# Handing the context over transposed, and a new order of the batches around it

### What does this kernel compute?

```python
def attention(query, key, value):              # Wq, Wk, Wv, Wo: 256 x 256
    q, k, v = query @ Wq.T, key @ Wk.T, value @ Wv.T    # 16 heads of 16
    attn = softmax(einsum('bhqd,bhkd->bhqk', q, k) * scale)
    return einsum('bhqk,bhkd->bhqd', attn, v) @ Wo.T + bo

def ffn(hidden):                               # rows of 256, 8 experts
    xf = layernorm(hidden) * ln_w + ln_b
    logits = xf @ router_w
    top_idx, top_score = argmax(logits), sigmoid(max(logits))
    for e, (g, u, d) in enumerate(experts):
        xe = xf * where(top_idx == e, top_score, 0)
        routed += silu(xe @ g) * (xe @ u) @ d
    shared = silu(xf @ sh_gate) * (xf @ sh_up) @ sh_down
    return hidden + routed + shared

x = x + tanh(g_xattn) * attention(layernorm(x), ctx, ctx)    # ctx: 16 x 375 x 256
x = x + tanh(g_ffn) * ffn(layernorm(x))
```

### What was edited?

The context is transposed on the host, so that its width is the partition axis when it is loaded; the transposes on TensorE go, and ScalarE and VectorE round and subtract from SBUF. Within a batch the output product, the value products (now in two halves), the turning of the maxima and VectorE's list stand in another order. A stack's queries are loaded ahead of its keys. The shared weights are loaded in two portions, between and behind the stacks of the last two batches, and the cleared rows after them. The last batch is written out by itself, with the turning and routing of the groups 0 and 1 between its scores; in the shared layer the router works two groups ahead, the ranks are taken within group 2, and buffers of the feed-forward part lie elsewhere in SBUF. The diff, cut to its core:

```diff
         s1 = ExitStack()
-        cin = [sb(f"cin{p}", [P, 3, D], scope=s1) for p in range(2)]
+        cin = [sb(f"cin{p}", [P, KC, NK], scope=s1) for p in range(2)]
...
         def _(sp):
             def load_ctx(b, p):
-                src = ctx[bass.ds(b, 1)]
-                sp.dma_start(cin[p][:, 0:2, :], src[:, 0:256, :].rearrange("a (c p) d -> p (a c) d", p=P))\
+                sp.dma_start(cin[p][:, :, :], ctx[bass.ds(b, 1)].rearrange("a (k p) n -> p (a k) n", p=P))\
                     .then_inc(cin_in[p], 16)
-                sp.dma_start(cin[p][0:NK - 256, 2, :], src[:, 256:NK, :].rearrange("a p d -> (a p) d"))\
-                    .then_inc(cin_in[p], 16)
             def load_ctx_after(b, p):
-                sp.wait_ge(ct_done, 2 * b - 2)
+                sp.wait_ge(ct_lo, 2 * b - 2)
                 load_ctx(b, p)
...
                     .then_inc(q_in[p][hh], 16)
             def load_stack(b, p, hh):
+                sp.wait_ge(sc_done, 6 * b - 12 + 3 * hh + 3)
+                load_queries(b, p, hh)
                 load_keys(b, p, hh)
-                load_queries(b, p, hh)
             def store_queries(g):
                 expert(i - 1)
                 batch(2 * i + 1, 1)
                 clear_rows(CLEARED * i, CLEARED)
+            batch(B - 4, 0)
+            for dst, w in ((rw_raw, router_w), (sg_raw, sh_gate)):
+                weight(dst[:, :, :], w).then_inc(sh_in, 16)
+            batch(B - 3, 1)
+            for dst, w in ((su_raw, sh_up), (sd, sh_down)):
+                weight(dst[:, :, :], w).then_inc(sh_in, 16)
             clear_rows(CLEARED * (B // 2 - 2), TILES - CLEARED * (B // 2 - 2))
-            for dst, w in ((sg_raw, sh_gate), (su_raw, sh_up), (sd, sh_down), (rw_raw, router_w)):
-                weight(dst[:, :, :], w).then_inc(sh_in, 16)
-            for b in range(B - 4, B):
-                batch(b, b % 2)
             for e in range(B // 2 - 3, E):
                 expert(e)
...
             out_rows = resid_dram.rearrange("(b s) d -> s b d", s=S)
-            for g in range(G):
+            def store_rows(g):
                 sp.wait_ge(y_ok, 2 * g + 2)
                 sp.dma_start(out_rows[:, GB * g:GB * g + GB, :], xall[:, GB * g:GB * g + GB, :]).then_inc(resid_out, 16)
...
                 need(sp, who_ok, t - 2)
                 sp.dma_start(xs[p][:, :], xs_dram[bass.ds(t * P, P), :]).then_inc(xs_in[p], 16)
+            for g in range(G - 1):
+                store_rows(g)
             sp.wait_ge(scat, 16 * B)
             for p in range(SLOTS):
                 load_rows(p, p)
+            store_rows(G - 1)
             with sp.Fori(1, TILES // SLOTS) as i:
                 for p in range(SLOTS):
...
             turn_weight(0, b0)
-            def turn_ctx(b, p, i, k):
-                if k == 0:
-                    pe.wait_ge(cin_in[p], 32 * i + 32)
-                need(pe, (v_a, v_v)[k], b - 1)
-                for c, (k0, n) in enumerate(KEY_CHUNKS):
...
                 scores(b, p, 1, 0)
                 maxima(8, 9)
+                if not first:
+                    output(b - 1, 2 * b + 2)
+                maxima(10, 11)
+                scores(b, p, 1, 1)
+                if nxt:
+                    project_v(b + 1, 1 - p, (2,), keys + 1)
+                maxima(12, 13)
                 if nxt:
                     turn_max(b + 1, 1 - p, 0)
-                    project_v(b + 1, 1 - p, (2,), keys + 1)
-                scores(b, p, 1, 1)
-                maxima(10, 11)
-                if not first:
-                    output(b - 1, 2 * b + 3 if nxt else 2 * B)
-                maxima(12, 13)
-                if exists(b + 3):
-                    turn_ctx(b + 3, 1 - p, i + 1 + p, 0)
+                values(b, p, 0, (0,))
                 scores(b, p, 1, 2)
                 maxima(14, 15)
-                if exists(b + 3):
-                    turn_ctx(b + 3, 1 - p, i + 1 + p, 1)
-                values(b, p, 0)
+                values(b, p, 0, (1,))
             pe.wait_ge(woT_ok, 2)
             max_scores(0, 0, (0, 1))
...
                 nc.tensor.matmul(b2[:, B * E:(B + 1) * E], ones[:, :], before[:, B, :], start=True, stop=True)\
                     .then_inc(rank_done, 1)
-            def group(g, last=False):
-                router_steps = {} if last else {g_lead(g) + n: step for n, step in
-                                                enumerate((turn_xf, router_logits, turn_logits))}
-                for f in range(FC):
+            def group(g):
+                ahead = g + 2 < G
+                gate_up(g, 0)
+                if g == 0:
+                    pe.wait_ge(turned_ok, B)
+                if g == 2:
+                    ranks()
+                for f in range(1, FC):
                     gate_up(g, f)
-                    if f in router_steps:
-                        router_steps[f](g + 1)
-                if g == G - 2:
-                    ranks()
+                    if g == 0 and f == 1:
+                        output(B - 1, 2 * B)
+                if ahead:
+                    turn_xf(g + 2)
                 down(g, 0)
+                if ahead:
+                    router_logits(g + 2)
                 down(g, 1)
-            pe.wait_ge(exp_ok, 6 * B)
-            pe.wait_ge(red, H * B)
-            turn_xf(0)
-            pe.wait_ge(sh_in, 64)
-            pe.wait_ge(sw_lo, 3)
-            router_logits(0)
-            output(B - 1, 2 * B)
-            turn_logits(0)
-            pe.wait_ge(turned_ok, B)
+                if ahead:
+                    turn_logits(g + 2)
+            last = B - 1
+            scores(last, 1, 0, 0)
+            turn_max(last, 1, 1)
+            values(last - 1, 0, 1)
             pe.wait_ge(v_a, B)
             pe.wait_ge(v_v, B)
+            turn_xf(0)
+            scores(last, 1, 0, 1)
+            scores(last, 1, 0, 2)
+            pe.wait_ge(red, H * B)
+            pe.wait_ge(sw_lo, 1)
+            router_logits(0)
+            scores(last, 1, 1, 0)
+            output(last - 1, 2 * B)
+            turn_logits(0)
+            scores(last, 1, 1, 1)
+            turn_xf(1)
+            scores(last, 1, 1, 2)
+            values(last, 1, 0)
+            router_logits(1)
+            values(last, 1, 1)
+            turn_logits(1)
+            pe.wait_ge(sw_lo, 3)
             pe.wait_ge(const_ok, 4)
             for g in range(G):
-                group(g, last=(g == G - 1))
+                group(g)
...
             put_weight(0, wkT[:, 0], b0, 1)
             def round_ctx(b, p, k):
-                act.wait_ge(ct_done, 2 * b + k + 1)
+                if k == 0:
+                    act.wait_ge(cin_in[p], 8 * (b - p) + 16)
                 need(act, vmm, 2 * b - 2)
-                copy(ctxT[p][:, 0, k, 0:NK], (b4, b5)[k][:, 0:NK]).then_inc(ct_hi, 1)
+                copy(ctxT[p][:, 0, k, 0:NK], cin[p][:, k, :]).then_inc(ct_hi, 1)
             def first_part(b, o):
...
                     second_part(b + 2, 0)
                     first_part(b + 2, 1)
                 exps(b, 0, 2)
-                if exists(b + 2):
-                    second_part(b + 2, 1)
                 if nxt:
                     put_values(b + 1, 1 - p)
                 exps(b, 1, 0)
+                if exists(b + 2):
+                    second_part(b + 2, 1)
+                exps(b, 1, 1)
                 if nxt:
                     put_max(b + 1, 1 - p, 0)
-                exps(b, 1, 1)
                 if exists(b + 3):
                     round_ctx(b + 3, 1 - p, 0)
...
-                    top_score(g + 1)
+                if g + 2 < G:
+                    round_xf(g + 2)
+            last = B - 1
+            exps(last, 0, 0)
+            put_max(last, 1, 1)
+            act.wait_ge(sh_in, 64)
+            act.wait_ge(vmm, 2 * B)
+            for o in range(2):
+                act.wait_ge(k_out[o], 16 * B)
+            round_shared(rw_hi, rw_raw)
+            exps(last, 0, 1)
             round_xf(0)
+            exps(last, 0, 2)
+            round_shared(sg_hi, sg_raw)
+            exps(last, 1, 0)
+            act.wait_ge(pv_done, 2 * B - 2)
+            round_shared(su_hi, su_raw)
+            exps(last, 1, 1)
             top_score(0)
+            round_xf(1)
+            exps(last, 1, 2)
             for g in range(G):
-                group(g, last=(g == G - 1))
+                group(g)
...
                         need(ve, vmm, 2 * b - 2)
-                    nc.vector.tensor_tensor(ctxT[p][:, 1, k, 0:NK], (b4, b5)[k][:, 0:NK], ctxT[p][:, 0, k, 0:NK],
+                    nc.vector.tensor_tensor(ctxT[p][:, 1, k, 0:NK], cin[p][:, k, :], ctxT[p][:, 0, k, 0:NK],
                                             ALU.subtract).then_inc(ct_lo, 1)
...
             def batch(b, p, first=False):
                 nxt = exists(b + 1)
                 if nxt:
-                    maxima(b + 1, (0, 1))
+                    maxima(b + 1, (0, 1, 2, 3))
                 if not first:
```

(234 more changed lines are left out.)

48 lines of the change are left out of this document (21 added, 27 removed).

### What did one profiled run look like?

One profiled execution on the slowest core, in us unless ns is written; L12 is line 12 of the kernel. 1 busy time (PEld: TensorE's weight loads), 2 busy tenths in 40 slices (PEclk: granted clock), 3 DMA queues, 4 the chain that ended last, 5 costly groups with the idle time before them and its releaser, 6 DMA issues. The chain is left out here.

```text
span 545.4 us, 13428 instructions
## 1 busy us (share of the span) xinstructions
PE 481.0 (88%) x4548; PEld 390.5 (72%) x4549; DVE 380.6 (70%) x859; ACT 267.6 (49%) x409; POOL 164.5 (30%) x169
## 2 busy tenths in 40 slices
PE   5675789999999999999959877899996899999993
PEld 5442577877778877788838655788885688888882
DVE  6893578777787887887846756877553578777761
ACT  3341556665566655666625542311212466666650
POOL 7350201111011110111101441452355144544542
PEclk9999599999999999999989987999999799999998
DMA  8969587698886989978983900720134112212200
GB/s 225 217 185 235 192 168 174 136 218 169 184 211 164 217 178 196 200 171 216 236 192 81 288 22 1 276 66 2 34 94 120 49 48 79 62 57 83 68 21 0
DMA packets 79459, 75.42 MB, mean 138 GB/s; under 512 B 31083, under 2 KB 70336, under 8 KB 79426
## 3 DMA queue, kind: packets, MB, share of 16 engines
q1 hardware_dynamic: 76642, 69.46, 53.0%
q0 software_dynamic: 2784, 5.52, 3.2%
HBM read 52.53 MB, written 23.91 MB: 140 GB/s over the span
## 5 line engine op out<-in xcount | busy, mean ns | idle before, releaser
L1268 DVE TENSOR_REDUCE negmax<-single 112x1 f32<-112x375 f32 x256 | 126.7, 536 | 15.9 <-PE single L590 14.3
L995 ACT ACTIVATE pT<-pair 128x896 f32<-128x896 f32 (+1 forms) x96 | 88.0, 916 | 38.5 <-PE pair L613 38.5
L590 PE MATMUL single<-kst,qst 96*112 96x375 bf16 x256 | 71.3, 346 | 24.7 <-DVE negmax L1268 11.1
L1711 POOL TENSOR_TENSOR scaled<-turned,rec 128x448 f32<-128x448 f32 x16 | 15.1, 942 | 179.2 <-DVE rec L1286 179.2
L613 PE MATMUL pair<-qst,kst 98*128 98x112 bf16 x768 | 55.9, 217 | 5.2 <-ACT pT L995 3.1
L590 PEld LDWEIGHTS single<-kst,qst 96*112 96x112 bf16 x256 | 28.5, 131 | 43.7 <-DVE negmax L1268 21.8
L613 PEld LDWEIGHTS pair<-qst,kst 98*128 98x128 bf16 x768 | 42.2, 100 | 15.8 <-issue 9.4
L509 PE MATMUL single<-ctxT,wkT 128*128 128x376 f32 x192 | 44.5, 372 | 2.9 <-ACT ctxT L901 1.7
L631 PE MATMUL single<-pT,vst 128*17 128x112 f32 (+1 forms) x1536 | 46.6, 264 | 0.0
L1764 POOL DMA_INDIRECT out<-resid,who x21 | 30.3, 1445 | 47.9 <-DVE resid L1576 45.7
L521 PE MATMUL single<-wvT,ctxT 128*128 128x256 f32 (+1 forms) x288 | 42.8, 293 | 0.0
(11 more groups left out here) (176 smaller groups left out, 919.4 us busy)
## 6 DMA issues: line engine op xcount, KB each, us to landing
k_parts_dram<-kp SPq DMA_DIRECT2D x32, 281.2 KB, 3.5
kst<-k_parts_dram SPq DMA_DIRECT2D x32, 281.2 KB, 4.3
kst<-k_parts_dram SPq DMA_DIRECT2D x32, 187.5 KB, 4.7
qst<-q_parts_dram SPq DMA_DIRECT2D x30, 168.0 KB, 5.4
cin<-in_ctx SPq DMA_DIRECT2D x16, 256.0 KB
eu<-in_L_ffn_up_w SPq DMA_DIRECT2D x8, 512.0 KB, 6.4
ed<-in_L_ffn_down_w SPq DMA_DIRECT2D x8, 512.0 KB, 7.5
eg<-in_L_ffn_gate_w SPq DMA_DIRECT2D x8, 512.0 KB, 6.9
```

The source lines that it names most:

```text
L590: nc.tensor.matmul((b2, b3)[h % 2][0:S, 0:NK], qst[p][0:ROWS, h * S:(h + 1) * S], kst[p][0:ROWS, h * NK:(h + 1) * NK], start=True, stop=Tr ...
L995: nc.scalar.activation(pT[hh][0:n, c, :].rearrange("p (a n) -> p a n", a=2), pair[0:n, :].rearrange("p (a n) -> p a n", a=2)[:, :, 0:4 * S ...
L1268: nc.vector.tensor_reduce(negmax[:, h:h + 1], (b2, b3)[h % 2][0:S, 0:NK], AX.X, ALU.max, negate=True).then_inc(red, 1)
```

### How fast was the old version?

| what | before |
|---|---|
| time, median of 3 runs | 551.07 us (543.82 to 554.05) |
| the profiled execution's own time | 547.12 us |
| its span | 545.4 us |
| TensorE busy | 481.0 us (88%) |
| TensorE weight loads | 390.5 us (72%) |
| VectorE busy | 380.6 us (70%) |
| ScalarE busy | 267.6 us (49%) |
| GpSimd busy | 164.5 us (30%) |
| mean granted clock of TensorE | 0.962 |

### Faster or slower?

Change in run time: +9.7%.

| | before | after |
|---|---|---|
| time, median of 4 runs each | 548.19 us (543.82 to 554.05) | 599.96 us (597.46 to 600.63) |
| ratio to before | | 1.0966 (95% interval 1.0883 to 1.1049) |
| span of the profiled execution | 545.4 us | 598.4 us |
| TensorE busy | 481.0 us (88%) | 497.1 us (83%) |
| VectorE busy | 380.6 us (70%) | 382.3 us (64%) |

What follows compares the result with a forecast made beforehand. The prediction took TensorE to set the pace in the attention stage. Its terms, 10 + 2 + 7 + 5 + 5 = 29 us off 551, gave 522 us, with a range of 507 to 538 us.

Steps and rivals of the forecast that it cites:

- TensorE sets the pace in the batches: Attention loop: TensorE, busy 19.49 of 20 us, sets the pace; removing context transposes saves 0.9 us a batch, about 10 us.
- The stall ahead of batch 14: Before batch 14's maxima: TensorE's 6.54 us wait for the queued key and query stack mostly goes, counted as 7 us.
- The 2 us counted for the prologue: Prologue: the two contexts turned there no longer need transposing, 2 us added to the gain.
- The passage into the shared layer: From attention into the shared FFN: turning and routing groups 0 and 1 fill the last batch's gaps, 5 of 9 us.
- The scatter: From 399.09 us until the first sorted tile lands at 423.31: ranks taken a group's length earlier gain 5 us.
- The prediction's own way to slower: Transfers near their limit hold the loop's old pace and TensorE stalls at the passage: 563 us; slower given 0.03.

### Why was the prediction wrong?

The prediction was 522 us with a range of 507 to 538; the kernel took 599.96 us, and went the other way.

**The main cause, which the prediction put at nothing.** The sum has no term for the new order of ScalarE's and VectorE's lists inside a batch, and gives no reason for that. The keys of a batch are projected in two halves; each half is split into three parts, stored to DRAM and loaded back as a stack for TensorE. The change moved two small operations on the second half: VectorE's subtraction behind the maxima of heads 6 and 7, and ScalarE's second part behind an exponential. The issue of that half's store then ended 8.7 us after the projection instead of 6.5. SyncE issues in program order and has both stores ahead of the loads, so the loads of the first half waited for it too, and TensorE could start the next batch's maxima on the key stack 17.0 us after the projection instead of 14.1. With the two operations alone put back, the changed kernel took 537.12 us; with only SyncE's list changed, so that the first half's loads stand between the two stores, 533.68 us. Put into the old kernel alone, the two moves cost 28 us (571.99 against 544.35). That is about half of the loss. Of the rest, the order of the loads is a part: with the keys ahead of the queries again, and nothing else put back, the changed kernel took 583.56 us.

**The step that failed: that TensorE sets the pace in the batches.** The busy share of 97% was read as the limit, and the 0.9 us of transposes a batch as a gain of 10 us over the batches. The trip of the keys through DRAM, from projection over three splits, store and load to the maxima of the next batch, was about as long: the maxima began 14.1 us after the projection and the next projection followed 2.3 us later, which is the 16.4 us of a batch. With only the transposes taken out of the old kernel, its time was 1.0023 of what it had been (0.9998 to 1.0048): between 100 and 260 us TensorE waited 4.4 us for the stack in eight places, up to 1.0 us each, and 3.8 us for VectorE's maxima. In the old trace TensorE waited for the stack's queries in five places, 2.1 us in all; these small waits fit two limits that are nearly level.

**How 2 us of lateness became 4 us a batch.** Against the kernel with both operations put back, the trip is 2.8 us longer in the batches compared: 1.9 us until the first half's key loads are issued (9.8 against 7.9 us after the projection) and 0.9 us from there to the maxima. Behind the wait of 3.61 us the granted clock is 0.56 for 3.9 us, most of them at the lower of the two levels, 1.2 and 2.4 GHz: 42 value products take 2.31 us instead of 1.32, and the way from the maxima to the next projection takes 3.92 us instead of 2.34. That way is part of the same loop of waits. TensorE's waits for the stack in 14 batches are 54.2 us against 18.1 us, and the last maxima come 56.0 us later (374.40 against 318.37); the 20 us that the waits do not account for agree with 14 times 1.6 us at the lower clock. The Trainium skill's page "TensorE: Matmul & The Clock Gate", under "HAM oscillation — how this bites in real kernels", describes this pattern: where TensorE waits for a transfer in every round, it is throttled again each time and pays in every round. The trace agrees, with a wait for the key stack in each of 14 batches and a granted clock of 0.87 from 66 to 362 us, where the same place of the kernel with both operations put back, 66 to 320 us, has 0.97.

**The stall ahead of batch 14, counted as 7 us: about right, and hidden.** In the old kernel the stack of batch 14 was queued behind shared weights and cleared rows, and TensorE waited 6.54 us for it. (By the issues in the trace these are 2.4 MB, two clearings of 385.5 KB and weights of 1544 KB, not the 3.5 MB of the prediction.) That wait does not return. In the changed kernel with the first half's loads between the two stores, the last maxima come 8.0 us earlier than in the old kernel (307.82 against 315.84), and no wait for the stack is longer than 2.0 us. The 2 us counted for the prologue are in these 8: the first projection of the loop starts 1.2 us earlier in the changed kernel (61.47 against 62.65).

**The passage into the shared layer, counted as 5 us: 3.3 us.** From the last maxima to the first gate product it shrank from 25.5 to 22.2 us; the direction was right and the size too large by half.

**The scatter, counted as 5 us: 0.6 us.** From the first gate product to the first one of a sorted tile it is 82.7 us instead of 83.3. The prediction had the ranks of the rows a whole group earlier; the change moves them ahead of three of the four gate products of the same group, some 7 us of work. They start 49.5 us after the first gate product where they started 52.4 us after it. VectorE did not reach the second hidden product of the first group in time, TensorE waited 3.46 us for it and then ran at the lower clock (four products in 1.86 us, 1.08 elsewhere). What was left went into the places, whose steps stand now between the hidden products, and the scatter began 57.9 us after the first gate product, as before (57.8).

**The prediction's own way to slower** had the transfers near their limit and the passage as the place of the loss, 563 us. The place was the batches, and the mean DMA share between 100 and 260 us fell from 0.83 to 0.63. Within a batch the transfers do crowd: the second store and the loads of both halves are issued from 158.0 to 163.4 us, and while TensorE stands, 163.0 to 166.6 us, the share is 1.12 by the profile's count. The median landing of the key loads is 6.1 us there, 4.8 us with the two operations put back and 4.0 us with the loads between the stores. How much of the loss is late issue and how much this crowding was not separated.

**What was left of the forecast gain.** The changed kernel with the loads between the stores is 11.5 us faster than the kernel before (533.68 against 545.22), not 29 us. Of the 13.4 us between the profiled executions (545.4 against 532.0), 8.0 us lie ahead of the last maxima, 3.0 us in the passage, 0.6 us from there to the first sorted tile, and the rest behind it.

### What carries over to other kernels?

In a pipeline whose data makes a trip through DRAM, compare the length of that trip with the length of a round before giving anything to a shorter stream on the busiest engine; when they are level, an engine can be 97% busy and a shorter stream on it still gain nothing. When a list is reordered, follow each moved operation to the store that it feeds, and from there down the issuing engine's list: everything behind that store is late too, whether it depends on it or not. A load that depends on one half is best issued directly behind that half's store; that one swap was worth 66 us here.

### What did the runs show of the hardware?

Transfers wait in the list of the engine that issues them, not in the DMA engines: with the second store early or out of the way the same loads of the first half's keys are issued 7.9 to 9.0 us after the projection, with it late and ahead of them 9.8 us after. The Trainium skill's page "DMA: Bandwidth & Descriptors", under "Anatomy of one DMA — SWDGE (gpsimd) path", says that a wait on a semaphore happens at the issuing sequencer before dispatch. The trace agrees for SyncE's list: the issues of the two stores take 4.43 us together where they took 2.21, and the key loads behind them are issued 9.8 us after the projection where they were issued 7.4 us after it.

Four scalings of routed rows on VectorE, the reason of the wait in the first group, took 6.35 us together; over the kernel such a scaling has a median of 350 ns, the longest 2521 ns, and each of the other three groups of four takes 1.14 us. The kernel after, timelines of VectorE, GpSimd and TensorE:

```profile
403.65 6.35 DVE L1454 TENSOR_SCALAR xe<-xf,score 112x256 f32<-112x256 f32 x4
409.92 0.61 DVE L1463 TENSOR_TENSOR hT<-silu,single 128x448 f32<-128x448 f32 x1
```

```profile
403.62 2.41 POOL L1751 TENSOR_TENSOR xf<-xf,lnb 112x1024 f32<-112x1024 f32 x1 [4.25 <-DVE xf L1401]
406.00 1.17 POOL L1756 TENSOR_SCALAR xn<-xn,tanhs 112x1024 f32<-112x1024 f32 x1
407.25 2.34 POOL L1760 TENSOR_TENSOR xall<-xall,xn 112x1024 f32<-112x1024 f32 x1
```

```profile
410.59 1.86 PE L745 MATMUL single<-xfT,su_hi 128*128 128x448 f32 x4 [3.46 <-DVE hT L1463]
```

The four run from 403.65 to 410.00 while three operations of GpSimd on SBUF run from 403.62 to 409.59, and the longest scaling is about as long as one of these. None of the three groups that take 1.14 us stands beside such an operation. The Trainium skill's page "SBUF — State Buffer", under "SBUF: two separate sides", says that VectorE, in some modes, and GpSimd take turns at a pair of ports for a whole instruction each. The trace agrees in time and length; no run here moved GpSimd's operations away, so the cause of these 6.35 us is read, not shown.
